# Low half of x on GpSimd, and a reordered passage between attention and the expert part

**Trace summary.** How to read it: one execution, slowest core, us unless ns; L and a number is a source line. 1 busy time by engine, 2 the same in 40 slices (tenths; PEclk the granted TensorE clock), 3 DMA queues, 4 the chain that set the end, 5 groups by cost and what they waited for, 6 DMA issues and landing times. The chain is left out here.

```text
span 1742.9 us, 47413 instructions
## 1 busy us (share of the span) xinstructions
PE 1620.4 (93%) x14578; PEld 1370.9 (79%) x14578; DVE 1424.3 (82%) x4938; ACT 1197.1 (69%) x3427; POOL 941.8 (54%) x1256
## 2 busy tenths in 40 slices
PE   5999999999999999999999994699999999999997
PEld 4788888888888888888888873588788888888886
DVE  5888888888888888888888864778878888888884
ACT  3878777787787787787877872466566666666652
POOL 2767676777776676766767762323333334333322
PEclk9999999999999999999999997899999999999998
DMA  5233323333333333332232321000001000000000
GB/s 187 74 77 82 81 74 83 77 75 83 76 81 78 76 81 79 75 84 76 75 83 75 79 59 30 13 1 20 20 24 32 18 18 18 18 18 18 22 23 12
DMA packets 104503, 99.15 MB, mean 57 GB/s; under 512 B 20689, under 2 KB 70610, under 8 KB 104146
## 3 DMA queue, kind: packets, MB, share of 16 engines
q1 hardware_dynamic: 103536, 96.72, 21.6%
q10 hardware_dynamic: 866, 1.26, 0.2%
HBM read 22.41 MB, written 8.39 MB: 18 GB/s over the span
## 5 line engine op out<-in xcount | busy, mean ns | idle before, releaser
L370 ACT ACTIVATE probs<-scores,neg_max 128x256 f32<-128x256 f32 (+1 forms) x1024 | 423.2, 429 | 100.9 <-DVE neg_max L488 98.0
L477 DVE SCALAR_TENSOR_TENSOR turned_ab<-qk_p,bqk_sb,turn_sb 128x512 f32<-128x512 f32 x512 | 358.7, 742 | 13.5 <-PE qk_p L593 12.2
L294 POOL TENSOR_TENSOR qk<-turned_ab,swapped_b 128x512 f32<-128x512 f32 x256 | 328.9, 1285 | 65.7 <-DMA swapped_b<-turned_ab 52.9
L488 DVE CUSTOM_DVE_ANT_0 scores<-scores,mask_sb 128x256 f32<-128x256 f32 (+1 forms) x1024 | 327.3, 390 | 5.3 <-PE scores L630 5.3
L301 POOL TENSOR_TENSOR probs<-probs,inv 128x256 f32<-128x256 f32 x256 | 157.4, 615 | 269.1 <-DVE inv L496 268.9
L1218 PEld LDWEIGHTS down<-w_sb,mid 128*128 128x128 f32 x2048 | 247.1, 192 | 30.3 <-DVE acc L1065 14.4
L593 PE MATMUL qk_p<-x_hl,w_hl 128*128 128x256 f32 x1536 | 252.4, 301 | 15.8 <-DVE turned_ab L477 10.3
L1218 PE MATMUL down<-w_sb,mid 128*128 128x128 f32 x2048 | 253.0, 277 | 8.7 <-DVE acc L1065 6.1
L357 ACT ACTIVATE probs_T<-turned_p 128x768 f32<-128x768 f32 x256 | 208.2, 813 | 76.9 <-PE turned_p L641 72.3
L304 POOL TENSOR_SCALAR probs<-probs,inv 128x256 f32<-128x256 f32 x512 | 240.2, 483 | 0.0
L593 PEld LDWEIGHTS qk_p<-x_hl,w_hl 128*128 128x128 f32 x1536 | 200.8, 192 | 47.8 <-issue 23.3
(11 more groups left out here) (116 smaller groups left out, 2617.1 us busy)
## 6 DMA issues: line engine op xcount, KB each, us to landing
swapped_b<-turned_ab SPq DMA_DIRECT2D x1024, 64.0 KB, 2.0
x_in<-in_x SPq DMA_DIRECT2D x32, 128.0 KB, 2.2
x_res<-in_x SPq DMA_DIRECT2D x32, 128.0 KB, 2.3
x<-x_new SPq DMA_DIRECT2D x32, 128.0 KB, 1.9
xb<-x SPq DMA_DIRECT2D x16, 256.0 KB, 2.8
xr<-x SPq DMA_DIRECT2D x16, 256.0 KB, 3.0
out<-fin SPq DMA_DIRECT2D x64, 64.0 KB, 1.7
w_sb<-in_w SPq DMA_DIRECT2D x2, 1024.0 KB, 8.8
```

The costliest lines, as they stand in the source:

```text
L294: pool.tensor_tensor(qk[row.parity][:, side, 2 * j:2 * j + 2, :], turned_ab[n % 4][:, 0, :, :], swapped_b[n % 4][:, :, :], ALU.add).then_i ...
L370: last = act.activation(probs[u % 4][:, h, at:at + keys], scores[u % 2][:, h, at:at + keys], ACT.Exp, scale=-1.0, bias=neg_max[u % 4][:, t ...
L477: last = dve.scalar_tensor_tensor(out=turned_ab[n % 4][:, :, c, :], in0=part, scalar=bqk_sb[:, col:col + 1], in1=turn_sb[:, side, :, :], o ...
L488: last = dve.tensor_tensor_reduce(s, s, mask_sb[:, COLS - keys:COLS], -1.0, 3.0e38, ALU.add, ALU.min, neg_max[u % 4][:, t, h:h + 1])
```

**Starting point.**

- time, median of 3 runs (lowest to highest): 1743.75 us (1740.67 to 1743.85)
- time of the profiled execution: 1744.95 us
- its span, first to last instruction: 1742.9 us
- TensorE matmul busy: 1620.4 us (93%)
- VectorE busy: 1424.3 us (82%)
- ScalarE busy: 1197.1 us (69%)
- GpSimd busy: 941.8 us (54%)
- mean granted TensorE clock: 0.985

**Task.**

```python
x = x + _layernorm(_L0_attn_ref(_layernorm(x), W_in, b_in, W_out, b_out))      # part 1, x: 32 x 256 x 128
x = x + _layernorm(_L0_ffn_ref(_layernorm(x), ...))                            # part 2

def _L0_attn_ref(x, W_in, b_in, W_out, b_out):      # 16 heads of 64, causal over 256 places
    q, k, v = split(x @ W_in.T + b_in); q, k = _rope(q), _rope(k)
    y = softmax(mask(q @ k.T / 8)) @ v
    return y @ W_out.T + b_out

def _L0_ffn_ref(x, ...):                            # here attention runs over the 32 rows, 16 heads of 8
    hn = layernorm(x, ln1_w, ln1_b)
    x1 = x + attention(hn @ in_proj_w.T + in_proj_b) @ out_proj_w.T + out_proj_b
    hn2 = layernorm(x1, ln2_w, ln2_b)
    gates = top-2 of softmax(hn2 @ router_w.T)      # 8 experts
    return x1 + sum_e gates_e * (gelu(hn2 @ w1[e]) @ w2[e])
```

**Modification.** In part 1 the low half of x is computed by GpSimd from a second copy, x_T, that ScalarE takes of side_p. The value product v0 waits for the high half, and for the low half only ahead of its third term. The last row's two output products are issued in parts, tile 1 into qk_p. In part 2 two inverse roots are taken in one instruction, the clearing of v_x is moved behind the first chunk's bias, VectorE spreads the first chunk's keys, and for the first chunk attention and its output projection are issued in another order.

```diff
+        x_T = sb("x_T", [D, COLS])
+        def out_bank(row, t):
+            return qk_p if is_last(row) and t == 1 else side_p
@@ wait_side_free
-                    return wait(pe, x_lo, row.count(1, 1))
+                    return wait(pe, x_copied, row.count(1, 1))
@@ GpSimd
+            def low_half_x(row):
+                pool.wait_ge(x_hi, row.count(1, 1))
+                pool.wait_ge(x_copied, row.count(1, 1))
+                pool.tensor_tensor(x_hl[row.parity][:, LO, :], x_T[:, :], x_hl[row.parity][:, HI, :].bitcast(F32),
+                                   ALU.subtract).then_inc(x_lo, 1)
...
                             weigh(row, u)
+                        if s == 3 and ahead == 1 and (b + 2).exists():
+                            low_half_x(b + 2)
                         row, n = unit(b, 2 * s, back)
                         if (row + 1).exists():
                             add_turned(row + 1, n)
@@ ScalarE
                         act.activation(x_hl[new.parity][:, HI, :], side_p[:, 0:COLS], ACT.Copy).then_inc(x_hi, 1)
+                        wait(act, x_lo, new.count(1, 0))
+                        act.activation(x_T[:, :], side_p[:, 0:COLS], ACT.Copy).then_inc(x_copied, 1)
@@ VectorE
-            def low_half_x(row):
-                dve.wait_ge(x_hi, row.count(1, 1))
-                dve.tensor_tensor(x_hl[row.parity][:, LO, :], side_p[:, 0:COLS],
-                                  x_hl[row.parity][:, HI, :].bitcast(F32), ALU.subtract).then_inc(x_lo, 1)
...
-                    if s == 3 and new.exists():
-                        low_half_x(new)
@@ TensorE, side jobs
-                    pe.wait_ge(x_lo, row.count(1, 1))
+                    pe.wait_ge(x_hi, row.count(1, 1))
                     for i, (of_w, of_x) in enumerate(TERMS):
+                        if job == "v0" and of_x == LO:
+                            pe.wait_ge(x_lo, row.count(1, 1))
@@ TensorE, step; ending = is_last(b) and s == STEPS - 1
+                    if ending:
+                        wait(pe, out_step, b.count(6, -4))
+                        out_product(b, 0, range(0, 5))
...
+                    if s == 0 and is_last(before) and not b.exists():
+                        for t in range(TILES):
+                            out_product(before, t, range(PAIRS - 1, PAIRS)).then_inc(out_ready, 1)
...
                     side(2 * s)
+                    if ending:
+                        pe.wait_ge(turned, b.count(8, 8))
+                        out_product(b, 1, range(0, 5))
                     if b.exists():
                         turn_probs(b, 2 * s + 1)
+                    if ending:
+                        for t in range(TILES):
+                            out_product(b, t, range(5, PAIRS - 1))
@@ part 2, GpSimd
-            pool.memset(v_x[:, :, :], 0.0)
...
+            def roots_of_two(variance, row):
+                pool.tensor_tensor(root1[:, 0, :], variance, eps_ct[:, :], ALU.add).then_inc(ln1_root, 1)
+                pool.wait_ge(ln1_root, row.count(4, 1))
+                pool.tensor_tensor(root1[:, 2, :], root1[:, 0, :], eps_ct[:, :], ALU.mult).then_inc(ln1_root, 1)
+                pool.wait_ge(ln1_root, row.count(4, 2))
+                pool.tensor_tensor(root1[:, 1, :], root1[:, 2, :], variance, ALU.add).then_inc(ln1_root, 1)
+                pool.wait_ge(ln1_root, row.count(4, 3))
+                pool.tensor_tensor(root1[:, 3:5, :], root1[:, 0:2, :], half_neg[:, :, :], ALU.pow).then_inc(ln1_root, 1)
...
-                    root(mv1[:, :, 1], root1, ln1_root, nxt, 7)
-                    (five more steps: mult, mult, add, pow, mult)
+                    roots_of_two(mv1[:, :, 1], nxt)
...
+                    if is_chunk(nxt, 0):
+                        pool.memset(v_x[:, :, :], 0.0).then_inc(v_zero, 1)
@@ part 2, ScalarE
             def spread(row, side, heads):
+                if side == 1 and is_chunk(row, 0):
+                    return
...
-                    if k == 6 and i.exists():
+                    if k == (5 if is_chunk(i, 0) else 6) and i.exists():
+                        copy_attended(i)
@@ part 2, VectorE
+            def spread_first_keys():
+                dve.wait_ge(k_ready, 1)
+                for n in range(4):
+                    dve.tensor_scalar(k_x[:, :, n, :], bank[BANK["k"]][:, :].rearrange("p (c s) -> p c s", c=CC),
+                                      hm_sb[:, 1, n:n + 1], bias_x[:, 1, n:n + 1], ALU.mult, ALU.add).then_inc(k_spread, 1)
...
                         if is_chunk(nxt, 0):
+                            spread_first_keys()
                             split_w1()
@@ part 2, TensorE
                     if k == 0:
+                        if is_chunk(i, 1):
+                            transposes("t2", z2, ...)
                         if i.exists():
                             score(i, (0, 1))
-                        if m.exists():
+                        if m.exists() and not is_chunk(i, 1):
                             transposes("t2", z2, ...)
...
+                    if k == 5 and is_chunk(i, 0):
+                        attend(i)
                     if k == 5 and nxt.exists():
                         transposes("t1", z1, ...)
                     if k == 5 and i.exists():
+                        if is_chunk(i, 0):
+                            project_attended(i)
+                        else:
+                            attend(i)
                     if k == 5 and nxt.exists():
                         (queries and keys of the next chunk)
-                    if k == 6 and i.exists():
+                    if k == 6 and i.exists() and not is_chunk(i, 0):
+                        project_attended(i)
```

More of the change, by code:

```diff
@@ L174, in attention_part @@
         x_hi = sem("x_hi")
+        x_copied = sem("x_copied")
         x_lo = sem("x_lo")
@@ L204, in side_row, with is_last @@
             return b + SIDE_ROW[job]
+        def is_last(row):
+            return row.static and row.number() == ROWS - 1
+        def out_bank(row, t):
+            return qk_p if is_last(row) and t == 1 else side_p
         def wait_side_free(pe, b, place):
@@ L502, in add_bias @@
                 dve.wait_ge(out_ready, row.count(2, t + 1))
-                dve.tensor_tensor(att[:, t, :], side_p[:, 0:D], ball_sb[:, t, :], ALU.add).then_inc(out_step, 1)
+                dve.tensor_tensor(att[:, t, :], out_bank(row, t)[:, 0:D], ball_sb[:, t, :], ALU.add).then_inc(out_step, 1)
             def finish(row):
@@ L596, in project_qk, with out_product @@
                 last.then_inc(qk_ready, 1)
+            def out_product(row, t, pairs):
+                pe.wait_ge(heads_done, row.count(PAIRS, pairs[-1] + 1))
+                for p in pairs:
+                    last = pe.matmul(out_bank(row, t)[:, 0:D], heads_T[row.parity][:, p, 128 * t:128 * t + 128],
+                                     wout_sb[:, p, :], start=p == 0, stop=p == PAIRS - 1, skip_group_check=True)
+                return last
             def side_job(job, row):
                 if job[0] == "o":
[L600 to L605, removed]
+                    out_product(row, int(job[3]), range(PAIRS)).then_inc(out_ready, 1)
                 elif job[0] == "x":
@@ L661, in side @@
                     job = SIDE_JOB[place]
-                    if job and side_row(job, b).exists():
+                    if job and side_row(job, b).exists() and not (job[0] == "o" and is_last(side_row(job, b))):
                         if job == "v0" and b.static and b.number() == -1:
@@ L676, in step @@
                     before, m = unit(b, 2 * s, -1)
+                    ending = is_last(b) and s == STEPS - 1
+                    if ending:
+                        wait(pe, out_step, b.count(6, -4))
+                        out_product(b, 0, range(0, 5))
                     if b.exists():
@@ L758, in second_part @@
         m32_sb = sb("m32_sb", [128, 16, ROWS], BF16)
-        half_neg = sb("half_neg", [128, CT])
+        half_neg = sb("half_neg", [128, 2, CT])
         eps_ct = sb("eps_ct", [128, CT])
@@ L767, in second_part @@
         mv1 = sb("mv1", [128, CT, 2])
-        root1 = sb("root1", [128, 7, CT])
+        root1 = sb("root1", [128, 5, CT])
         y0 = [sb(f"y0_{i}", [128, CT, D]) for i in range(2)]
@@ L825, in second_part @@
         v_spread = sem("v_spread")
+        v_zero = sem("v_zero")
         s_ready = sem("s_ready")
@@ L881, in steps, with is_chunk @@
                 run(Row(0, i, CHUNKS))
+        def is_chunk(row, number):
+            return row.static and row.number() == number
         x1_chunks = x1.rearrange("c s d -> (c s) d").rearrange("(i t p) d -> i p t d", p=128, t=CT)
@@ L909, in _ @@
         def _(pool):
-            pool.memset(half_neg[:, :], -0.5)
+            pool.memset(half_neg[:, :, :], -0.5)
             pool.memset(eps_ct[:, :], EPS)
-            pool.memset(v_x[:, :, :], 0.0)
             pool.memset(e_base[:, :, :], float(np.e)).then_inc(c_made, 1)
@@ L919, in root @@
```

(42 more changed lines are left out.)

**Effect.** Slower: a run takes 0.68% more time than it did.

| | before | after |
|---|---|---|
| time, median (lowest to highest) | 1743.8 us (1740.67 to 1744.1) | 1754.72 us (1753.44 to 1756.93) |
| span of the profiled execution | 1742.9 us | 1751.4 us |
| TensorE matmul busy | 1620.4 us | 1621.1 us |
| VectorE busy | 1424.3 us | 1414.3 us |
| q14, instruction packets | 60, 0.49 MB | 123, 0.98 MB |

The changed kernel takes 1.0068 times as long, 95% interval 1.0051 to 1.0086: it is 10.9 us slower, where 16.2 us less had been forecast.

What follows compares the result with a forecast made beforehand. The prediction took the attention part, 60 to 1040 us, as bound by TensorE. It summed 11 us from v0's wait and 5.2 us from the passage to 16.2 us less, so 1727.5 us, between 1723 and 1737.

Steps and rivals of the forecast that it cites:

- The wait for the low half of x: Attention part: TensorE's v0 waits for VectorE's low half, 30 times 0.42 us, 12.7 us; v0 would wait for others instead.
- 11 of these 12.7 us: Attention part: the gain counted from taking away v0's wait for VectorE's low half of x.
- the step that VectorE, rid of its subtraction: Attention rows: VectorE loses 0.42 us a row, so its turn, which TensorE asks for next, comes earlier too.
- ScalarE's extra copy: Attention rows: some 0.4 us, delays the copy of turned probabilities from 987.6 to 988.0, just before TensorE's 988.20.
- GpSimd was to subtract: Attention rows: at about 988.4, behind its weighing, in about 0.65 us; only the third term needs it, at 991.4.
- The passage between attention and the expert part: Between the parts: tail 3.3, root chain about 1.0, splitting of w1 0.6, first chunk's order 0.3; sum 5.2 us.
- Its tail: End of part 1: one pair of product and add left, about 3.9 off, partial products give back about 0.6: 3.3.
- Behind the load 1.9: Part 2's start: root chain about 1.0, w1 splitting against the score maxima 0.6, first chunk's order 0.3.
- The roots: Root chain, 1068.21 to 1071.73 us: loses two steps and one power, about 1.0 us.
- The way to slower: Attention rows: 0.4 us on TensorE's awaited copy in 32 rows, only the passage pays: 1751.4 us; chance of slower 0.04.
- GpSimd's later rotation: Attention rows, in the case for slower: it takes back what v0 gains; no size of its own given.

Runs made afterwards that it cites:

- the passage alone: The changed kernel with the low half of x back on VectorE, v0 waiting for it again; passage and part 2 stay new: 1739.91 us, ratio 0.9973.

**Why the prediction was wrong.**

**The step that failed.** The prediction priced what the change adds to ScalarE by its duration alone, as a copy of 0.4 us a row that ends just before TensorE wants the next result, and its sum had no term for where instructions lie in the program. That place cost about 20 us, more than the 16.2 us that the whole change was to gain.

**The main cause.** The change puts six more instructions into ScalarE's program ahead of its loop over pairs of rows and three more into the loop, so that the loop's code runs from place 526 to 849 where it ran from 520 to 840. At the new place ScalarE sits idle for about 2.3 us, with nothing in the profile to hold it, at each of the 12 jumps back to the top (27.2 us in all), while the instruction queue moves 60 packets more (103 against 43 between 60 and 1040 us). TensorE waits 19.2 us in all for the copy that ScalarE makes next. With the place alone changed, by 20 instructions without work ahead of the old kernel's untouched loop, the old kernel went from 1743.2 to 1762.9 us and showed 12 stalls and 102 packets. With 90 such instructions put where ScalarE is idle anyway, the changed kernel went from 1754.7 to 1734.5 us, without a stall and with 43 packets. That settles it from both sides: about 20 us are the place of a loop's code.

The Trainium skill, "Runtime: NRT & Kernel Launch", section "Instruction fetch mechanics", says that the instruction memory of an engine is filled in sequential blocks by a DMA queue of its own, and that a taken branch whose target is not in it forces a fetch before execution goes on. By that rule the traces agree: the wait sits at the jump and nowhere else in the loop, and two instruction packets start within the one that lasts from 227.73 to 230.11 us. That ScalarE waits for these packets is a reading of the trace, which does not name the engine that a packet is for. The runs do not measure the size of the blocks; they show that loops at 520 to 840 and 616 to 939 run without a stall and those at 526 to 849 and 540 to 860 with one.

**The wait for the low half of x was to go: right.** TensorE's wait ahead of the first value product of a row, v0, 12.7 us in 30 rows, was removed in full.

**11 of these 12.7 us were to be gained: too much.** Rows without a stall went from 31.87 to 31.62 us, 0.25 us a row and not 0.37, which is 7.7 us over 31 rows. By the medians it was 5.4 us (1739.9 with the passage alone against 1734.5 with both and the loop moved). The reason lies in the step that VectorE, rid of its subtraction, would start the turn of queries and keys that TensorE asks for next earlier too. It starts earlier, but by less than the subtraction's 0.42 us, since the inverse of the sums had run beside the tail of the subtraction and now stands in front of the turn by itself. The timeline of VectorE and TensorE with the passage alone, where the old order holds:

```profile
990.22 0.14 DVE L495 DVE_READ_ACCUMULATOR2_ANT neg_max<- 128x1 f32 x1
990.22 0.42 DVE L472 TENSOR_TENSOR x_hl<-side_p,x_hl 128x256 fp32r<-128x256 f32 x1
990.55 0.17 DVE L503 RECIPROCAL inv<-sums 128x4 f32<-128x4 f32 x1
...
990.63 1.38 DVE L484 SCALAR_TENSOR_TENSOR turned_ab<-qk_p,bqk_sb,turn_sb 128x512 f32<-128x512 f32 x2
...
992.07 0.96 PE L600 MATMUL qk_p<-x_hl,w_hl 128*128 128x256 f32 x6
```

and with the low half on GpSimd and the loop moved by 90 places ahead of the first row:

```profile
988.64 0.14 DVE L506 DVE_READ_ACCUMULATOR2_ANT neg_max<- 128x1 f32 x1
988.67 0.18 DVE L514 RECIPROCAL inv<-sums 128x4 f32<-128x4 f32 x1
988.78 1.41 DVE L495 SCALAR_TENSOR_TENSOR turned_ab<-qk_p,bqk_sb,turn_sb 128x512 f32<-128x512 f32 x2
...
990.24 0.41 PEld L609 LDWEIGHTS qk_p<-x_hl,w_hl 128*128 128x128 f32 x3 [0.30 <-DVE turned_ab L495]
```

From the last maximum to the start of the turn it is 0.41 us in the one and 0.14 in the other: 0.27 us, and all but one of the full rows show the same two distances to 0.01 us. That is about what a row gained. The waits of TensorE's weight loads for the turn, 60 to 1040 us, grew in turn, from the first line to the second:

```profile
PEld qk_p L600 <- DVE turned_ab L484: 12.1, 32, 0.4
```

```profile
PEld qk_p L609 <- DVE turned_ab L495: 21.7, 62, 0.7
```

So the wait had moved in part to the limit beside it. Why the medians show 5.4 us and the rows 7.7 stays open. Part of it can lie behind the attention: in the profiled execution with the loop moved at an idle place, the stretch from the first chunk's load to the end took 682.8 us against 678.0 with the passage alone. The load took 3.87 us in it against 2.74, and the mean granted TensorE clock over the first 90.5 us was 0.77 against 0.79; that execution was the slowest of its four.

**ScalarE's extra copy was to end just before TensorE wants the next one: right in time.** The copy took 0.40 us, and with the loop moved TensorE did not wait for the turned probabilities between 60 and 1040 us. Its place in the program is what failed, as told above.

**GpSimd was to subtract in about 0.65 us: 0.73 us,** and TensorE never waited for it between 60 and 1040 us.

**The passage between attention and the expert part, forecast at 5.2 us: 3.3 by the medians.** Its tail, from the last write of x_hl to the first chunk's load, gave 3.1 us (forecast 3.3): 74.3 us against 77.4, and 74.2 with the passage alone. Behind the load 1.9 had been counted, and no gain is shown. The traces have 678.0 us from the load to the end in the changed kernel and with the passage alone, against 679.0 before; but the old kernel with its loop moved by 20 places, whose code behind the load is the old one, took 677.3. The steps themselves were there. The roots gave their 1.0 us: from the first step to the normalising 2.5 us against 3.6, with the power over eight values at 1.67 us. What followed took it back, as the chain of work that ended last shows, first before, then with the passage alone:

```profile
1063.90 2.77 DMA xb<-x
...
1091.28 0.79 DVE st L1043 x4
...
1111.75 0.58 PE bank L1234
```

```profile
1060.39 2.74 DMA xb<-x
...
1086.01 0.79 DVE st L1086 x4
...
1103.03 1.45 ACT q_x L1009 x2
1104.48 2.69 ACT k_x L1009 x4
...
1108.39 0.43 PE bank L1278
```

Counted from the load's start, VectorE is through with the first chunk's maxima at 27.38 us before and at 25.62 with the passage alone, 1.8 us earlier. The second chunk's scores begin at 47.85 and at 48.00: ahead of them ScalarE's spreading of that chunk's queries and keys, 4.1 us, now stands on the chain. The changed kernel's own load, 3.51 us in its profiled run against 2.77 before, does not explain this, as the load with the passage alone took 2.74.

**The way to slower that the prediction named** came to 1751.4 us, near the measured time but by another road. It had ScalarE's 0.4 us land on TensorE in every row, and GpSimd's later rotation take back the gain. With the same work and the loop moved the kernel took 1734.5 us, so that road was not taken, and the nearness of the number is chance.

**What to carry to other kernels.**

When a change adds instructions to an engine that runs a loop, look at its code as well as its time: count how many instructions lie ahead of the loop and in it, and after the run compare the instruction packets (here 60 to 123) and the "issue" waits at the loop's top before judging the change by its time. Here the loss came once per turn, whatever the work in it, and moving the loop by 90 places with instructions at an idle place undid it; moving the old loop by 20 places brought it about. So a new place has to be measured; moving the code alone promises nothing. When a wait is taken away, look for the next one at the same spot: here the gain was the distance to it (0.27 us), not the length of the wait (0.42 us). A difference of 1 us between two single traces is no gain yet: the same code behind the load took 679.0 us in one execution and 677.3 in another.

**What the runs showed of the hardware.**

A jump back to the top of ScalarE's loop cost it 2.1 to 2.3 us on average where the loop's code lay at 540 to 860 and at 526 to 849, and no wait that the trace shows at 520 to 840 and at 616 to 939. With the body untouched, 20 places made 19.7 us of 1743 us.

Waits on a semaphore long raised are not free either. Ninety instructions that do only that put ScalarE's first row 5.8 us later, though some of them ran while it was still loading its table (4.12 to 5.40 us), so on average one cost at least 64 ns. Twenty of them in the same spot put the first row 0.12 us later, and ninety where ScalarE stood idle put the row behind them no later.
